# Mixture-of-experts block: expert rows placed in DRAM during attention, results scattered to their token

## The chip, the core and the metric

The kernel runs on one NeuronCore of a Trainium2 chip. The metric is the time of one execution on the device in microseconds (us). The engines are TensorE (PE, with its weight loads shown as PEld), VectorE (DVE), ScalarE (ACT), GpSimd (POOL) and SyncE (SP). SP, ACT and POOL issue DMAs, which all run on the core's 16 DMA engines.

## The reference, cut to what matters

A transformer block over 8 batches of 256 tokens (2048 tokens, width 256). First comes causal polynomial attention (16 heads, scores to the fourth power), then a second norm, and then a mixture of experts: 64 experts, 6 chosen for each token, beside a shared gated layer.

```
x = x + ga * attention(layernorm(x) * (1 + ca) + sa)
h = layernorm(x) * (1 + cb) + sb                    # called h2 in the kernel
probs = softmax(h @ gate_w.T); topk_w, topk_idx = top_k(probs, 6); topk_w /= sum(topk_w)
for each token t, each chosen expert e:             # 2048 * 6 = 12288 pairs
    y[t, e] = silu(h[t] @ w1[e].T) @ w2[e].T        # inner width 176
routed = sum_e topk_w * y ;  shared = (silu(h @ g.T) * (h @ u.T)) @ down.T
out = x + gb * (routed + shared)
```

## The kernel before

All data is fp32. The code is one program for each engine, ordered by hand and tied together by semaphores. It has four stages.

**Attention** is a loop over steps `h` (64 steps, two for each of 32 groups of heads, then `DRAIN` steps), written out on every engine. `due(h, lag)` says which batch b has a side task in step h: the task of batch b is placed at step 8b + lag. For every group POOL masks the squared scores (`causal`, line 1540); for every turn of two batches it scales the keys (1531, 1532); for every batch it applies the second modulation (`shift`, lines 338 and 340, lag 18), which makes h2. SP then stores h2 to `h2_dram`. At lags 22 to 25 DVE's `route` picks six experts for each token (a 0/1 `mask`) and adds up the counts (`cum`).

**Routing** runs after the last batch. The mask gives for every pair (token, expert) a slot in a list of 160 tiles of 128 slots, sorted by expert, each expert beginning at a new tile (`slot_i`). SP learns the expert of each tile (`e_of`). The inverse list, the token of each slot (`tok_of`), is made by one-hot products: for each of 16 token tiles, DVE (1384, 1387), ACT (1029, 1034) and POOL (1572) build one-hots, and PE multiplies them (749, `collect`).

**The expert stage** runs over the 160 tiles, 8 to a round (`RING`). For each tile POOL gathers 128 rows of h2 by token into `xg` (1587, behind a copy of the indices, 1596), PE turns them (766), DVE copies them to `xgT` (1405), PE multiplies by w1 (777), ACT applies silu (1049), PE multiplies by w2 (788), DVE copies to `yb` (1412, `PARTS` = 4 buffers), and ACT issues the store to `y_dram`, in slot order. SP loads w1 and w2 (176 KB each) for each tile into 8 buffers. Tiles behind the last used one do the same work, with the last expert's weights and token 0's row for every slot. PE's `step` is: turn tile g+1, inner product of tile g, outer product of tile g-2.

**The combine stage.** DVE first makes the weight of each choice (`weight`, 18 instructions, lines 1464 to 1467). PE computes the shared layer in four turns of 512 tokens: gate and up products in three chunks (829), each put through silu by ACT (1077) and multiplied by DVE (1459, `gated_up`), then the down product (837). For each of 16 token tiles POOL gathers six sets of 128 result rows (1609), DVE adds the six weighted sets to the shared result (1487) and applies gate and residual (1494, 1495), and SP stores the output.

Of the kernel before, what the change touches and what calls it, by code (L numbers as in the profile page):

```python
# [30 lines left out]
P = 128  # L31
# [10 lines left out]
SCALAR_HOTS, VECTOR_HOTS = 3, 1  # L42
# [3 lines left out]
DRAIN = 18  # L46
# [13 lines left out]
SLOT_TILES = -(-ROUTED_TILES // RING) * RING  # L60
SHARED = 352
# [6 lines left out]
for _name, _n in (("ident", P), ("centre", P), ("centre_swap", P), ("var", P), ("cos", N), ("sin", N),  # L68
                  ("one", 1), ("eps", 1), ("token", TILES), ("steps", TOK // P)):
    CST[_name] = (_at, _at + _n)  # L70
    _at += _n
# [4 lines left out]
for _name, _n in (("before", P), ("ones", P), ("exp_before", NEXP), ("exp_upto", NEXP),  # L76
                  ("tiles", SLOT_TILES), ("slots", P)):
    HST[_name] = (_at, _at + _n)
    _at += _n
# [3 lines left out]
def build(nc, x, w_qkv, w_out, ln_cols, gate_t, w1_t, w2_t, gu_t, down_t, c_t, wmod, cst, hst, out):  # L83
    with ExitStack() as ctx:
# [7 lines left out]
        h2_dram = nc.dram_tensor("h2_rows", [TOK, E], F32, kind="Internal").ap()  # L92
        y_dram = nc.dram_tensor("expert_rows", [SLOT_TILES * P, E], F32, kind="Internal").ap()

# [17 lines left out]
        slot_i = sb("slot_i", [P, TILES * 8], I32)  # L112
        slot_g = sb("slot_g", [P, TILES * 8], I32)
        slot_s = sb("slot_s", [P, TILES * 8], I32)
        col_g = sb("col_g", [P, TILES * 8])
        col_s = sb("col_s", [P, TILES * 8])
        tok_of = sb("tok_of", [P, SLOT_TILES], U32)
        n_col = sb("n_col", [NEXP, 1])
        n_cmp = sb("n_cmp", [NEXP, TILES])
        t_col = sb("t_col", [NEXP, 1])  # L120
        t_col16 = sb("t_col16", [NEXP, 1], F16)
        t_wide = sb("t_wide", [NEXP, P], F16)
        e_end = sb("e_end", [NEXP, 1])
        e_cmp = sb("e_cmp", [NEXP, SLOT_TILES], F16)
        e_row = sb("e_row", [1, SLOT_TILES])
        e_of = sb("e_of", [1, SLOT_TILES], I32)
# [19 lines left out]
        h2 = early("h2", [P, 2, TPB, E])  # L146
# [42 lines left out]
        pos1 = late("pos1", [P, TILES, NEXP])  # L189
        slot8 = late("slot8", [P, TILES, 8])  # L190
        hot_s = late("hot_s", [P, 2, TOPK, P], F16)
        col_now = late("col_now", [P, 2, TOPK])
        apart = late("apart", [P, 2, SCALAR_HOTS, P], F16)
        hot_g = late("hot_g", [P, 2, TOPK, SLOT_TILES], F16)
# [4 lines left out]
        ti = late("ti", [P, RING], U32)  # L199
        xg = late("xg", [P, RING, E])  # L200
# [5 lines left out]
        ki = late("ki", [P, TPG, TOPK], U32)  # L206
        acc = late("acc", [P, 2, E])
# [69 lines left out]
        s_h2d = [sem(f"h2_stored{i}") for i in range(2)]  # L277
# [9 lines left out]
        s_t = sem("expert_tiles")  # L287
        s_pos = sem("positions")
        s_e = sem("expert_of_tile_sum")
# [3 lines left out]
        s_hot = sem("one_hots")  # L293
        s_cols = sem("slot_columns_ready")
        s_pcol = sem("slot_column_copied")
        s_phot = sem("one_hots_of_gpsimd")
        s_apart = sem("distances_squared")
        s_ahot = sem("one_hots_of_scalar")
        s_hotm = sem("one_hots_used")
        s_tok = sem("token_of_slot")  # L300
# [4 lines left out]
        s_ti = sem("tile_indices")  # L305
# [5 lines left out]
        s_xT = sem("rows_turned_copied")  # L311
        s_m1 = sem("inner_product")
# [3 lines left out]
        s_ystored = sem("all_rows_stored")  # L316
        s_slots = sem("slots_ready")
        s_ki = sem("choice_indices")
        s_yg = [sem(f"choices_gathered{i}") for i in range(TPG)]
        s_share = sem("choice_shares")  # L320
        s_acc = sem("choices_summed")
        s_final = sem("rows_final")
        s_out = [sem(f"out_stored{i}") for i in range(2)]
# [18 lines left out]
        def bank_of(j, u):  # L342

            return (5, 6, 0, 1)[u] if j == 0 else (5, 6, 5, 6)[u]
# [1356 lines left out]
```

## Time and profile before

| | us |
|---|---|
| median of 3 runs | 813.94 |
| lowest and highest | 807.96, 817.28 |
| the profiled execution's own time | 810.27 |
| its span | 808.5 |

The span is the time from the first to the last recorded piece of work. Busy times are those in which an engine executed an instruction; semaphore waits, register instructions and DMA issues are not counted. The granted clock is that of TensorE, 1.00 being full speed.

### The profile page before, as it was taken

How to read it: one execution, taken by the hardware profiler on the slowest of the kernel's cores; microseconds unless marked ns; L12 is line 12 of the kernel's file. 1: busy time of each engine (PE TensorE's matmuls, PEld its weight loads, DVE VectorE, ACT ScalarE, POOL GpSimd, SP SyncE). 2: the span in 40 equal slices, each digit the busy share in tenths (PEclk: the TensorE clock that was granted, in tenths of full speed). 3: DMA queues.
4: the chain of work that ended last, by engine and by line, in shares of the span. 5: the costliest groups of instructions: out<-in, count | busy, mean ns of one | idle time of the engine just before them, and what ended most of it. 6: DMA issues, size and time to landing. Idle time of an engine off the chain costs nothing.

```text
span 808.5 us, 16086 instructions
## 1 busy us (share of the span) xinstructions
PE 637.9 (79%) x4209; PEld 484.8 (60%) x4209; DVE 413.9 (51%) x1028; ACT 220.6 (27%) x480; POOL 389.9 (48%) x573
## 2 busy tenths in 40 slices
PE   2999999998764357999999999999695997847320
PEld 2456666556543136998988888888595974414110
DVE  2457586786753794433433333333232359745453
ACT  2156557546531481121111111111111110000000
POOL 0024144352531376656556556555444217767774
PEclk9999999999985557999999999999989898987665
DMA  7001011101110544999999999999999843433332
GB/s 273 0 1 56 1 41 41 40 1 41 40 53 13 128 122 124 296 298 309 299 311 308 282 309 288 299 289 301 236 255 209 245 139 91 117 104 111 111 109 79
DMA packets 85728, 128.71 MB, mean 159 GB/s; under 512 B 12376, under 2 KB 61240, under 8 KB 85696
## 3 DMA queue, kind: packets, MB, share of 16 engines
q1 hardware_dynamic: 50368, 73.75, 29.6%
q0 software_dynamic: 12288, 33.57, 15.9%
q10 hardware_dynamic: 23040, 20.98, 8.0%
q8 instruction: 17, 0.28, 0.1%
q14 instruction: 15, 0.12, 0.0%
HBM read 103.06 MB, written 25.20 MB: 159 GB/s over the span
## 4 chain that ended last, share of the span: by engine, by line
PE 40%; POOL 16%; issue 13%; DVE 11%; DMA 9%; SPq 7%; ACT 2%; POOLq 1%; DVEq 0%; ACTq 0%
POOL yg L1609 11%; PE PS L777 10%; PE PS L788 8%; DMA w1b<-w_t 7%; SPq L418 3%; POOL xg L1587 3%; PE PS L488 3%; PE PS L604 2%; PE PS L766 2%; DVE hot_g L1387 2%; PE PS L627 2%; SPq L426 2%; SPq L422 2%; PE PS L500 2%; PE PS L509 1%
## 5 line engine op out<-in xcount | busy, mean ns | idle before, releaser
L1587 POOL DMA_INDIRECT xg<-h_rows,ti x152 | 149.6, 984 | 122.0 <-POOL ti L1596 95.1
L777 PE MATMUL PS<-xgT,w1b 128*88 128x128 f32 x1280 | 172.8, 279 | 19.0 <-DMA w1b<-w_t 17.8
L1412 DVE COPY yb<-PS 128x256 f32<-128x256 f32 x160 | 68.0, 425 | 219.2 <-PE PS L788 199.5
L777 PEld LDWEIGHTS PS<-xgT,w1b 128*88 128x88 f32 x1280 | 149.4, 160 | 29.1 <-issue 22.6
L788 PE MATMUL PS<-w2b,hx 88*128 88x256 f32 x640 | 166.1, 382 | 0.0
L1049 ACT ACTIVATE hx<-PS 88x256 f32<-88x256 f32 x160 | 60.8, 380 | 293.4 <-PE PS L777 290.2
L788 PEld LDWEIGHTS PS<-w2b,hx 88*128 88x128 f32 x640 | 109.8, 192 | 9.1
L1609 POOL DMA_INDIRECT yg<-expert_rows,ki x96 | 96.3, 1003 | 37.4 <-issue 24.4
L1540 POOL TENSOR_SCALAR_AFFINE_SELECT s<-s 128x512 f32<-128x512 f32 x64 | 41.3, 648 | 112.4 <-ACT s L932 110.7
L1405 DVE COPY xgT<-PS 128x256 f32<-128x256 f32 x160 | 66.6, 416 | 9.0 <-PE PS L766 8.0
L766 PE MATMUL PS<-cs,xg 128*128 128x128 f32 x320 | 62.9, 278 | 4.6 <-DMA xg<-h_rows,tok_of 4.5
L837 PE MATMUL PS<-down_sb,sact 128*128 128x256 f32 (+1 forms) x96 | 30.9, 495 | 36.2 <-DVE sact L1459 35.7
L766 PEld LDWEIGHTS PS<-cs,xg 128*128 128x128 f32 x320 | 45.6, 144 | 22.0 <-DMA xg<-h_rows,tok_of 5.2
L932 ACT ACTIVATE s<-PS 128x768 f32<-128x768 f32 x64 | 48.4, 810 | 34.3 <-PE PS L604 34.3
L1245 DVE TENSOR_TENSOR s<-s 128x1152 f32<-128x1152 f32 x32 | 49.3, 1541 | 10.8 <-POOL s L1540 10.4
L837 PEld LDWEIGHTS PS<-down_sb,sact 128*128 128x128 f32 (+1 forms) x96 | 24.1, 257 | 44.8 <-issue 33.2
L829 PE MATMUL PS<-h2T_all,gu_sb 128*128 (+3 forms) x96 | 42.6, 595 | 3.4 <-DVE sact L1459 2.8
L1487 DVE SCALAR_TENSOR_TENSOR acc<-yg,wk,acc 128x256 f32<-128x256 f32 x80 | 39.0, 487 | 7.3 <-DVE acc L1487 1.8
L1596 POOL COPY ti<-tok_of 128x1 uint32 x152 | 29.1, 191 | 24.8 <-PE PS L766 22.9
L627 PE MATMUL PS<-s,va 128*32 128x256 f32 x256 | 21.3, 404 | 17.9 <-DVE o_sb L1260 17.9
L488 PE MATMUL PS<-hT,wqkv_sb 128*128 128x512 f32 x64 | 32.4, 638 | 2.0 <-ACT hT L863 2.0
L829 PEld LDWEIGHTS PS<-h2T_all,gu_sb 128*128 128x128 f32 (+1 forms) x96 | 17.0, 181 | 26.7 <-issue 21.3
(155 smaller groups left out, 773.9 us busy)
## 6 DMA issues: line engine op xcount, KB each, us to landing
w1b<-w_t SPq DMA_DIRECT2D x160, 176.0 KB
w2b<-w_t SPq DMA_DIRECT2D x160, 176.0 KB
expert_rows<-yb ACTq DMA_DIRECT2D x160, 128.0 KB
mod_row<-modulation_rows SPq DMA_DIRECT2D x8, 512.0 KB, 4.2
xg<-h_rows,ti POOLq DMA_INDIRECT x152, 5.8
h_rows<-h SPq DMA_DIRECT2D x8, 256.0 KB, 2.2
out<-acc SPq DMA_DIRECT2D x16, 128.0 KB, 2.3
x_all<-x SPq DMA_DIRECT2D x1, 1536.0 KB, 12.2
```

Of the source, the lines that this page charges most:

```text
L488: last = mm(PS[:, bank_of(j, u), :], wqkv_sb[:, k, (u + 2) % 4 * P:((u + 2) % 4 + 1) * P], hT[:, j % 2, k, :], start=(k == 0), stop=(k == ...
L766: last = nc.tensor.transpose(PS[:, b, c * P:(c + 1) * P], xg[:, slot, c * P:(c + 1) * P], ident)
L777: last = mm(PS[0:IP, 4 + b, i * P:(i + 1) * P], w1b[:, slot, c, i * IP:(i + 1) * IP], xgT[:, b, c, :], start=(c == 0), stop=(c == EC - 1))
L788: last = mm(PS[:, 6 + b, 0:E], hx[:, slot % PARTS, i, :], w2b[:, slot, i, :], start=(i == 0), stop=(i == IC - 1))
L829: last = mm(PS[0:cn_, 2 * (i % 2) + which, :], gu_sb[:, k, w0:w0 + cn_], h2T_all[:, k, bass.ds(j * GROUP, GROUP)], start=(k == 0), stop=(k ...
L837: last = mm(PS[:, 4 + t, 0:E], sact[0:cn_, i, t * P:(t + 1) * P], down_sb[0:cn_, i, :], start=(i == 0), stop=(i == len(SH_CHUNKS) - 1))
L1049: a(hx[:, slot % PARTS, :, :].rearrange("p i n -> p (i n)"), PS[0:IP, 4 + b, 0:IC * P], ACT.Silu)\
L1245: v.tensor_tensor(m, m, m, ALU.mult).then_inc(s_s4, 1)
L1405: v.tensor_copy(xgT[:, b, :, :].rearrange("p c n -> p (c n)"), PS[:, b, 0:E]).then_inc(s_xT, 1)
L1412: v.tensor_copy(yb[:, part, :], PS[:, 6 + b, 0:E]).then_inc(s_yb, 1)
L1587: g.indirect_dma_start(out=xg[:, slot, :], out_offset=None, in_=h2_dram, in_offset=bass.IndirectOffsetOnAxis(ap=index, axis=0)).then_inc(s ...
L1609: g.indirect_dma_start(out=yg[:, b, k, :], out_offset=None, in_=y_dram, in_offset=bass.IndirectOffsetOnAxis(ap=ki[:, b, k:k + 1], axis=0))\
```

## The change

- **DRAM room.** `h2_dram` goes. Each expert has its own room in a DRAM tensor `x_dram` of 64 x 17 x 128 rows of W = 263 floats: 256 of h2, the token's six rows in rooms, and the number of its first result row. SP writes zeros to the first 128 rows of each room (8 DMAs, after the modulation rows).
- **During attention** DVE does `shift`. PE computes the positions of a batch (`positions`, three fp16 products, lag 27) and DVE turns them into rows (`slots`, lag 27). At lags 28 to 35 POOL issues 12 scatters for each batch (`scatter_x`), one for each of two token tiles and six choices; `DRAIN` grows from 18 to 30. `h2` has three buffers. The last batch's side work uses another PSUM bank. Subtracting the maximum of the logits is done by POOL batch by batch (`less_max`, lag 26).
- **Routing.** The one-hots and `collect` go. A few small operations on 64 x 160 give each tile its expert, its first row in the room, and which rows of it are repeated or empty. An expert's last tile reads the last 128 rows of its list, so rows can occur twice.
- **Expert stage.** ACT issues the load of a tile's 128 consecutive rows; SP only loads weights, with 8 register values read at once. DVE computes for each tile where its 128 result rows go (`destination`, three small operations), and POOL scatters them to `y_dram`, which is now ordered by token and choice. Rows that are repeated or empty get an index beyond the bounds and are left out. The 22 operations of the choice weights (`share`, `weight`) are spread over DVE's first 22 tiles.
- **Combine stage.** SP loads each token tile's 128 x 6 rows in one DMA of 768 KB; POOL applies gate and residual; ACT stores the output; four `acc` buffers.

The core of the diff:

```diff
+            def scatter_x(b, t, k):
+                at = 8 * (TPB * b + t) + k
...
+                pool.wait_ge(s_h2, b + 1)
+                pool.wait_ge(s_slots, b + 1)
+                g.indirect_dma_start(out=x_dram, out_offset=bass.IndirectOffsetOnAxis(ap=slot_i[:, at:at + 1], axis=0),
+                                     in_=h2[:, b % 3, t, :], in_offset=None).then_inc(s_xs[b % 3], 16)
...
-                if due(h, 18) is not None:
-                    shift(g, pool, due(h, 18))
+                if due(h, 26) is not None:
+                    less_max(due(h, 26))
+                for lag in range(28, 36):
+                    if due(h, lag) is not None:
+                        for n in range(3 * (lag - 28) // 2, 3 * (lag - 27) // 2):
+                            scatter_x(due(h, lag), n // TOPK, n % TOPK)
...
+            def destination(tile, slot, rnd):
+                at = bass.ds(tile, 1)
+                dve.wait_ge(s_xg[slot], 16 * (rnd + 1))
+                v.tensor_scalar(hit[:, slot, :], xg[:, slot, E:E + TOPK], row_all[:, at], None, ALU.is_gt)\
+                    .then_inc(s_hit, 1)
+                dve.wait_ge(s_hit, tile + 1)
+                v.tensor_reduce(rank[:, slot:slot + 1], hit[:, slot, :], AX_X, ALU.add).then_inc(s_rank, 1)
+                dve.wait_ge(s_rank, tile + 1)
+                v.scalar_tensor_tensor(out=dest[:, slot:slot + 1], in0=rank[:, slot:slot + 1],
+                                       scalar=xg[:, slot, E + TOPK:W], in1=row_base[:, at],
+                                       op0=ALU.add, op1=ALU.add).then_inc(s_dest, 1)
...
+            def scatter_y(tile):
+                pool.wait_ge(s_yb, tile + 1)
+                pool.wait_ge(s_dest, tile + 1)
+                g.indirect_dma_start(out=y_dram, out_offset=bass.IndirectOffsetOnAxis(ap=dest[:, tile % RING:tile % RING + 1], axis=0),
+                                     in_=yb[:, tile % PARTS, :], in_offset=None, bounds_check=TOK * TOPK - 1,
+                                     oob_is_err=False).then_inc(s_yd[tile % PARTS], 16)
...
+            def rows_of(at, slot):
+                act.dma_start(xg[:, slot, :], x_dram[bass.ds(at, P), :]).then_inc(s_xg[slot], 16)
...
+                for r in range(RING):
+                    tile = RING * q + r
+                    act.wait_ge(s_xt, tile - RING + 1)
+                    act.wait_ge(s_dest, tile - RING + 1)
+                    rows_of(start[r], r)
+                    inner_silu(tile - AHEAD, (r - AHEAD) % RING)
...
+            for part in range(PARTS):
+                sp.wait_ge(s_yd[part], 16 * (SLOT_TILES // PARTS))
+            for i in range(TILES):
+                if i >= TPG:
+                    sp.wait_ge(s_acc, i - TPG + 1)
+                sp.dma_start(yg[:, i % TPG, :, :].rearrange("p k f -> p (k f)"),
+                             y_dram[i * P * TOPK:(i + 1) * P * TOPK, :].rearrange("(p k) f -> p (k f)", k=TOPK))\
+                    .then_inc(s_yg[i % TPG], 16)
...
+            for i in range(TILES):
+                pool.wait_ge(s_acc, i + 1)
+                g.tensor_tensor(acc[:, i % TPG, :], acc[:, i % TPG, :], gate_row[:, i // 2, :], ALU.mult).then_inc(s_gate2, 1)
```

## Rows read from the trace of the kernel before

**Rows 1.** Busy time by stage: window, its length, then each engine's busy time.

```profile
138.00:230.00 92.00, 79.16 (x759) 53.08 (x758) 63.85 (x156) 51.96 (x100) 38.36 (x46) 0.96 0.11 35
357.00:570.00 213.00, 209.31 (x1434) 184.30 (x1433) 78.44 (x205) 39.15 (x103) 124.05 (x213) 1.00 0.97 299
570.00:661.00 91.00, 74.94 (x485) 66.99 (x484) 27.30 (x71) 12.92 (x34) 29.80 (x51) 0.92 0.89 224
661.00:808.50 147.50, 72.95 (x192) 40.98 (x192) 89.16 (x158) 7.16 (x12) 99.70 (x112) 0.75 0.35 101
```

**Rows 2.** The chain that ended last, from the end of routing to the experts.

```profile
307.63 2.99 DMA xg<-h_rows,tok_of
310.67 0.69 PE PS L766 x2
```

**Rows 3.** POOL in time: two masks in attention, two gathers: start, length, idle before.

```profile
137.75 1.34 POOL L1540 TENSOR_SCALAR_AFFINE_SELECT s<-s 128x512 f32<-128x512 f32 x2 [3.74 <-ACT s L932]
...
228.34 1.34 POOL L1540 TENSOR_SCALAR_AFFINE_SELECT s<-s 128x512 f32<-128x512 f32 x2 [3.19 <-ACT s L932]
...
308.88 0.95 POOL L1587 DMA_INDIRECT xg<-h_rows,tok_of  x1 [0.30 <-issue]
...
669.25 1.55 POOL L1609 DMA_INDIRECT yg<-expert_rows,ki  x1 [0.30 <-issue]
```

**Rows 4.** POOL and DVE at the same time in attention, and DVE alone.

```profile
220.36 1.27 POOL L338 TENSOR_TENSOR h<-h,mod_row 128x512 f32<-128x512 f32 x1
220.43 2.42 DVE L1245 TENSOR_TENSOR s<-s 128x1152 f32<-128x1152 f32 x1
189.65 1.36 DVE L1245 TENSOR_TENSOR s<-s 128x1152 f32<-128x1152 f32 x1 [1.00 <-POOL s L1540]
```

**Rows 5.** Expert stage, 340 to 540 us: DMA queues, then issues with time to landing.

```profile
q1 hardware_dynamic: 23056, 34.21, 54.9%
q0 software_dynamic: 4782, 13.06, 21.5%
q10 hardware_dynamic: 13858, 12.62, 19.8%
...
xg<-h_rows,ti POOLq DMA_INDIRECT x100, 5.6
```

**Rows 6.** The same for its end, 570 to 655 us.

```profile
q1 hardware_dynamic: 7926, 11.77, 47.5%
q0 software_dynamic: 1335, 3.63, 30.0%
...
xg<-h_rows,ti POOLq DMA_INDIRECT x26, 7.5
```

**Rows 7.** Groups of instructions by line: busy, mean ns of one, idle before them.

```profile
L1412 DVE COPY yb<-PS 128x256 f32<-128x256 f32 x160 | 68.0, 425 | 219.2 <-PE PS L788 199.5 <-DMA expert_rows<-yb 19.4
L1347 DVE TENSOR_REDUCE t_col<-n_cmp 64x1 f32<-64x16 f32 x1 | 0.2, 161 | 0.0
L1609 POOL DMA_INDIRECT yg<-expert_rows,ki x96 | 96.3, 1003 | 37.4 <-issue 24.4 <-POOL ki L1606 13.0
L1487 DVE SCALAR_TENSOR_TENSOR acc<-yg,wk,acc 128x256 f32<-128x256 f32 x80 | 39.0, 487 | 7.3 <-DVE acc L1487 1.8
L1466 DVE TENSOR_TENSOR ex<-ex,comb 128x1024 f32<-128x1024 f32 x6 | 7.3, 1224 | 0.2
L1137 DVE TENSOR_TENSOR x_all<-gated,x_all 128x512 f32<-128x512 f32 x8 | 5.5, 691 | 0.3
```

**Rows 8.** PE in time: two expert tiles' transposes, then one turn of the shared layer.

```profile
355.95 0.38 PE L766 MATMUL PS<-cs,xg 128*128 128x128 f32 x2
...
357.92 0.38 PE L766 MATMUL PS<-cs,xg 128*128 128x128 f32 x2
...
685.60 10.46 PE L829 MATMUL PS<-h2T_all,gu_sb 128*128 x24
...
699.86 7.14 PE L837 MATMUL PS<-down_sb,sact 128*128 128x256 f32 x24 [3.79 <-DVE sact L1459]
```

## Prediction: where the gain comes from, and what the scatters cost

> **What bounds the kernel now.** I first read the busy times by stage [rows 1] and then the chain that ended last, to find a different bound in each stage. In attention PE is busy 79 of 92 us and DVE 64; POOL has only 38 us of work. Routing, where DVE, ACT, POOL and PE make the one-hots, ends with a gather that lands at 310.6, and PE's first turn of expert rows is at 310.7 [rows 2]. From there to 570 PE is full (209 of 213 us) and so are the DMA engines (0.97). Within this stage the ACT column counts tiles, one silu each: 103 in 213 us, 2.07 us a tile. From 570 to 661 it is 34 tiles in 91 us, 2.68 a tile. Counting back, 23 tiles lie before 357, so about 126 tiles come before 570 and 34 after: these I read as the empty ones. The combine stage takes 147.5 us, of which POOL's gathers fill 96.3 busy plus 37.4 idle just before them [rows 7]: POOL bounds it, with PE at 73 us and DVE at 89.
>
> **Part 1, to the first expert tile.** The one-hots, their products and the gathers' start go, but 96 scatters come onto POOL, which executes in order. The trace has no scatter. The nearest row is a gather of the same 128 indices: 0.95 us with 0.30 us before it, 1.25 back to back, and 1.55 + 0.30 = 1.85 for one beside a busy DVE [rows 3]. So a scatter costs p between 1.25 and 1.85 us; I take 1.3, near the mean gather (1.003 + 0.30) [rows 7], since its waits are mostly satisfied. The first scatter stands at step 28, by the mask that was at 137.75 (group 14). From there POOL must do 18 masks at 1.34 = 24 us, one scaling of keys (four operations near 0.8, 3 us), the subtractions of the maximum (3 us), and 96p = 125 us: 155 us. POOL would end at 293 if it never waited. Per group that is 3 x 1.3 + 1.34 + 0.4 = 5.6 us, where a group took (228.34 - 137.75)/17 = 5.3 us [rows 3]. So POOL becomes the bound: attention grows by some 5 us, which is inside the same sum, because 45 of the 96 scatters stand behind the last mask. Where a group is slower than POOL, POOL still waits, and I give that 4 us: last issue at 297. Queued behind it on ACT are the row loads, which wait for all scatters. Landing, issue and landing again: 2.99 us each as the first gather shows [rows 2], plus one for registers: 304. Against 310.7 this is **-7 us**. The whole routing stage is gone, but POOL's queue takes its place. Bounds: p = 1.25 gives 299, p = 1.85 gives 357.
>
> The rest of this part costs nothing: zeroing the rooms is 64 x 128 x 1052 B = 8.6 MB while DMA is idle (share 0.11), 30 us at 299 GB/s [rows 1], long before the first scatter; the third norm on waits for scatters of three batches ago, which POOL has behind it by two steps or more;  `shift` on DVE is two operations of 0.69 [rows 7] and `slots` some 1.5 us, together 3 us for each batch of four groups (21 us), on a DVE busy 64 of 92 us; uncovered it would be 8 x 3 = 24 us. It also removes POOL's two-input operations, beside which DVE's took 2.42 us instead of 1.36 [rows 4].
>
> **Part 2, the expert stage.** Moving loads from POOL to ACT and stores from ACT to POOL moves no bytes. In packet time [rows 5] weights (q1) fill 0.549 of the period of 2.07, 1.14 us a tile, gathered rows (q0) 0.215, 0.44 us, and results (q10) 0.198, 0.41 us: 1.99 together. PE's own work is 1.97 us, the distance of two tiles' transposes with PE busy in between [rows 8]. After the change rows are 1052 B; by bytes against weights (134 KB to 360 KB) or against the gather, 0.42 to 0.45 us. The scatter writes 12288 of 126 x 128 rows in used tiles, 0.76 of them, so 0.33 (or 0.43 if left-out rows cost the same). Sum 1.89 to 2.02, and packets filled 0.96 of the time before; I take a period of 2.03: 102 tiles x 0.04 = -4 us. In the empty tiles the gather of one row 128 times costs 0.30 x 85/26 = 0.98 us, more than twice its price before, and with weights at 0.475 x 2.68 = 1.27 and results at 0.41 the sum is 2.66 [rows 6]; now they read 128 different rows and write none: 1.27 + 0.43 = 1.7, under PE's 1.97. 34 x 1.98 = 67 us instead of 91: -24.
> Against that, DVE. Three small operations that wait for each other and for the row load are 0.16 each plus hops, 0.6 in all; with two copies of 0.43 that is 1.45 us a tile, hidden under PE; uncovered it would be 0.6 on each of 160 tiles, 96 us. For the first 22 tiles an operation of 1.22 us is added [rows 7]: 2.7 a tile, and DVE sets the pace: 24 tiles in 66 us instead of 48, +18. Expert stage: 350 + 18 - 4 - 24 = 340, **-10 us**.
> The Trainium skill (DMA: Bandwidth & Descriptors, How a descriptor splits into AXI transactions) speaks against the rows of 1052 B: they do not start on a 256 B boundary, so bytes below the start are fetched too. As an estimate from that page, some 128 B more per row would make 0.43 into 0.48 and the period 2.07, 4 us on the sum; no row here has such a start.
>
> **Part 3, combine.** 96 gathers at 1.39 ((96.3 + 37.4)/96) become 16 loads of 768 KB, at the expert stage's 299 GB/s 2.6 us each [rows 1]: off the path. The 18 weight operations (22 us) are gone from its head. What is left is PE and DVE taking turns. PE needs 10.5 us for gate and up and 7.1 for down [rows 8]; DVE's six additions are 6 x 0.52 = 3.1 us a tile, each `gated_up` 0.65 to 0.69, as other operations of 128x512 [rows 7]. DVE's order is combine, gated_up, combine, gated_up, combine, gated_up, combine, so from the start of one down product to the next: down and first gate/up chunk 10.6, silu 0.6, gated_up 0.65, then twice combine and gated_up 7.5: 19.6. First turn 12.3, three turns 59, last turn 1.8 + 4 x 3.1 = 14.2, then POOL's gate and residual (0.65 each, half of 1.27 [rows 4]) and the store, 4.5: 90. If POOL's two operations hold DVE for their length, as 2.42 against 1.36 shows [rows 4], it is up to 103. Between the two I take 96, since part of POOL's work falls where DVE waits: against 148 that is **-52 us**. All this is at full clock, as PE had from 357 to 570; in the combine stage of before it was 0.75 on average, with PE busy half of the time [rows 1]. PE will be busy nine tenths of a turn; if it stayed at 0.75, 17.6 us of products would become 23.5, +20 us in all.
>
> The Trainium skill (GPSIMD Engine Reference, Specifications) says the same of the SBUF interfaces that POOL shares with DVE: they collide when a DVE instruction has two SBUF inputs. By that rule, which the row bears out, the stage would tend to 103.
>
> **Sum.** -7 - 10 - 52 = -69: 808.5 becomes 739.5 in span. The profiled execution (810.27) lies 3.7 under the median of 813.94; from the median the result is 745.
>
> **Rivals.** (a) The y scatters pace the experts. `copy_y` waits for the scatter four tiles back; copy, hop, 1.0 us of issue and landing must fit four periods: period = (landing + 1.6)/4. With 5.6 us (the gather's median [rows 5]) this is 1.8, hidden; with 7.5 [rows 6] it is 2.28, +0.25 on 136 tiles: 779. For: ACT's stores already stalled DVE for 19.4 us [rows 7]. The same form holds for ACT's loads, only four tiles ahead. Against: less is in flight. Chance 0.2. (b) POOL is dearer in attention, p = 1.6: +29, 774. Chance 0.15. (c) Slower: a scatter to DRAM costs POOL over 2.0 us. 69/96 = 0.72 on top of 1.3 is the break-even; beyond it POOL also paces the tiles. At p = 2.4 the start moves by 106 and 136 tiles by 0.4 each: about 905. For: no row shows a scatter, and `bounds_check` is new. Against: gathers of equal size never passed 1.55 + 0.30 where I looked. Chance 0.08. (d) DVE and PE overlap better than I think and p = 1.25: 728. Chance 0.15. (e) No effect because the bound merely moved to POOL everywhere: needs p near 2.0, chance 0.03. My forecast: 0.39.
>
> **The numbers.** Predicted 745. The range 715 to 790 leaves out (c), (e) and the mixture of (a) and (b), about 0.2. Over 1% is what a measurement of this kernel can tell from no change (its runs lie 1.1% apart). Faster 0.88, same 0.03, slower 0.09.
>
> **What would show it.** POOL: scatters near 1.0 us with 0.3 between, the last one near 297; PE's first turn at 304; DVE full in the first 24 tiles; 2.0 us a tile to the end without the slow last 34; a combine stage near 96 us with turns of 20 to 22. Wrong it would be if scatters took 1.6 us or more, or if DVE's yb copies waited for them throughout.

## The result, and the profile after

The changed kernel takes 761.62 us (median of 4 runs, 757.72 to 766.26); the kernel before, run beside it, takes 815.61. The ratio is 0.9355, with a 95% interval of 0.9269 to 0.9442. The prediction said 745, so the direction was right, the size was 17 us off, and the value lies in the range of 715 to 790.

First the busy times by stage of the changed kernel, to be laid beside [rows 1]. The columns are the window, its length, the busy time of PE, PEld, DVE, ACT and POOL, then the granted clock, the DMA share and GB/s. The stages are attention, experts, combine.

```profile
138.00:254.00 116.00, 96.14 (x826) 64.24 (x825) 74.93 (x195) 55.72 (x106) 88.95 (x94) 0.85 0.23 79
323.00:675.00 352.00, 326.89 (x2240) 288.91 (x2240) 230.70 (x822) 62.12 (x161) 158.26 (x158) 0.99 0.86 252
675.00:764.50 89.50, 64.95 (x192) 36.33 (x192) 58.52 (x109) 7.15 (x12) 25.85 (x35) 0.91 0.47 164
```

In spans of the profiled executions (808.5 before, 764.5 after) the account is as follows; each stage ends where the next begins, and the boundaries of the kernel before are those of the prediction.

| stretch | before | predicted | after |
|---|---|---|---|
| start of the expert stage | 310.7 | 304 | 323.1 |
| expert stage | 350 | 340 | 352 |
| combine to the end | 148 | 96 | 89.4 |

So nearly the whole gain is the combine. The start of the experts moved the wrong way, and the expert stage did not get shorter in this trace. Two things must be kept in mind with this table. First, the start of 310.7 is that of the second tile: PE's first transposes of the kernel before are at 309.11, so the start moved by 14.0 us rather than 12.4, and the expert stage before took 351.6 us:

```profile
309.11 0.69 PE L766 MATMUL PS<-cs,xg 128*128 128x128 f32 x2 [3.61 <-DMA xg<-h_rows,tok_of]
```

Second, the trace of the changed kernel is of the slowest of its four runs (766.26 us, 4.6 above their median), and that of the kernel before lies 5.3 under the median of 815.61. So the stages add up to 44 us of the 54 by which the medians differ. Two later runs that leave the expert stage as it is have it at 343 and 345 us, so its length here is known to some 9 us only.

What happened at the start is in the chain that ended last (start, length, what): the last scatter, its landing, the first load of rows, PE.

```profile
312.20 0.96 POOL expert_inputs L1559
313.16 0.31 issue
313.47 7.18 DMA expert_inputs<-h,slot_i
...
320.85 2.13 DMA xg<-expert_inputs
322.98 0.14 issue
323.12 0.99 PE PS L775 x3
```

The last scatter is issued at 313.5, not 297, and lands after 7.2 us, not 3. The price of most scatters was as predicted, 0.96 us and 0.3 before it. 17 of the 96 took 1.25 us or more, up to 2.16, 13 us more in all, and each of them ran while DVE executed an operation with two tensor inputs (start, length, idle before, POOL and then the DVE operation beside the long one):

```profile
142.49 1.33 POOL L1542 TENSOR_SCALAR_AFFINE_SELECT s<-s 128x512 f32<-128x512 f32 x2
143.98 2.16 POOL L1559 DMA_INDIRECT expert_inputs<-h,slot_i  x1 [0.16 <-issue]
146.44 0.96 POOL L1559 DMA_INDIRECT expert_inputs<-h,slot_i  x1 [0.30 <-issue]
...
143.93 1.36 DVE L1278 TENSOR_TENSOR s<-s 128x1152 f32<-128x1152 f32 x1 [1.01 <-POOL s L1542]
```

Next the expert stage. PE's waits in it, 375:655 (engine, line, what it waited for, us, times, longest):

```profile
PE PS L775 <- DMA xg<-expert_inputs: 18.0, 17, 2.7
PE PS L786 <- DVE xgT L1416: 1.3, 4, 0.5
```

In the kernel before, PE did not wait for rows between 357 and 661 us, only 17.8 us for weights. The reason for the new waits stands in the chain, at a place where ACT begins a round of eight tiles: it reads eight register values one after the other (line 1044), and only then issues the row load on which the chain then hangs.

```profile
491.17 0.04 ACT hx L1040
...
491.58 0.55 ACTq L1044
...
492.15 0.15 ACTq L1044
...
493.73 0.15 ACTq L1044
...
494.19 0.03 issue
494.23 5.62 DMA xg<-expert_inputs
```

From 491.2 to 494.2 ACT issues no load. A load is issued four tiles (some 8 us) before its use; after the gap some 5 us are left, and the landing takes 5.2 us in the median. That is a reading of one trace; the experiments test it.

Last the combine: groups by line (busy, mean ns of one, idle before), and PE in time. The additions L1509 answer to L1487 in [rows 7], the products to [rows 8].

```profile
L1509 DVE SCALAR_TENSOR_TENSOR acc<-yg,wk,acc 128x256 f32<-128x256 f32 x80 | 44.2, 553 | 2.9
L1593 POOL TENSOR_TENSOR acc<-acc,gate_row 128x256 f32<-128x256 f32 x16 | 11.6, 726 | 57.4 <-DVE acc L1509 57.4
```

```profile
687.34 5.46 PE L847 MATMUL PS<-down_sb,sact 128*128 128x256 f32 x24 [1.40 <-DVE sact L1498]
692.64 10.46 PE L839 MATMUL PS<-h2T_all,gu_sb 128*128 x24
705.29 5.46 PE L847 MATMUL PS<-down_sb,sact 128*128 128x256 f32 x24 [2.19 <-DVE sact L1498]
```

A turn of 512 tokens takes 705.29 - 687.34 = 17.95 us; 19.6 to 22 was predicted.

### The profile page after: what moved, and what is told of

Its sections match the earlier page's. It is cut to its first block, busy times and chain, and to the rows that moved or that the text cites. A ratio compares the mean times of both kernels' runs of the same rounds, so it can differ in the third digit from the quotient of the medians.

```text
span 764.5 us, 15811 instructions
## 1 busy us (share of the span) xinstructions
PE 619.0 (81%) x4135; PEld 469.8 (61%) x4135; DVE 471.2 (62%) x1416; ACT 197.6 (26%) x417; POOL 350.7 (46%) x381
## 4 chain that ended last, share of the span: by engine, by line
PE 45%; DVE 19%; DMA 14%; issue 9%; POOL 5%; ACTq 4%; ACT 3%; POOLq 0%; SPq 0%; DVEq 0%
DMA xg<-expert_inputs 12%; PE PS L786 10%; PE PS L797 7%; DVE acc L1509 4%; POOL expert_inputs L1559 4%; ACTq L1044 4%; PE PS L500 3%; PE PS L775 3%; PE PS L839 3%; PE PS L847 2%; PE PS L634 2%; PE PS L657 2%; PE PS L521 2%; PE PS L512 2%; PE PS L522 1%
## 5 line engine op out<-in xcount | busy, mean ns | idle before, releaser
L1583 POOL DMA_INDIRECT choice_rows<-yb,dest x160 | 160.5, 1003 | 202.9 <-DVE yb L1435 187.3
L786 PE MATMUL PS<-xgT,w1b 128*88 128x128 f32 x1280 | 169.5, 276 | 4.9 <-DVE xgT L1416 4.8
L1559 POOL DMA_INDIRECT expert_inputs<-h,slot_i x96 | 105.7, 1101 | 26.6 <-issue 25.2
L775 PEld LDWEIGHTS PS<-cs,xg 128*128 128x128 f32 x320 | 43.4, 143 | 75.0 <-issue 31.8
L1278 DVE TENSOR_TENSOR s<-s 128x1152 f32<-128x1152 f32 x32 | 44.0, 1376 | 14.6 <-POOL s L1542 13.8
L1509 DVE SCALAR_TENSOR_TENSOR acc<-yg,wk,acc 128x256 f32<-128x256 f32 x80 | 44.2, 553 | 2.9
L1426 DVE SCALAR_TENSOR_TENSOR dest<-rank,xg,row_base 128x1 uint32<-128x1 f32 x160 | 35.4, 221 | 16.9
L1593 POOL TENSOR_TENSOR acc<-acc,gate_row 128x256 f32<-128x256 f32 x16 | 11.6, 726 | 57.4 <-DVE acc L1509 57.4
L1421 DVE TENSOR_SCALAR hit<-xg,row_all 128x6 f32<-128x6 f32 x160 | 36.9, 231 | 0.0
L657 PEld LDWEIGHTS PS<-s,va 128*32 128x32 f32 x256 | 6.1, 115 | 45.9 <-issue 44.5
```

Of the source, the lines that this page charges most:

```text
L775: last = nc.tensor.transpose(PS[:, b, c * P:(c + 1) * P], xg[:, slot, c * P:(c + 1) * P], ident)
L786: last = mm(PS[0:IP, 4 + b, i * P:(i + 1) * P], w1b[:, slot, c, i * IP:(i + 1) * IP], xgT[:, b, c, :], start=(c == 0), stop=(c == EC - 1))
L1509: ins = v.scalar_tensor_tensor(out=acc[:, t, :], in0=yg[:, t, k, :], scalar=wk[:, k, i:i + 1], in1=src, op0=ALU.mult, op1=ALU.add)
L1559: g.indirect_dma_start(out=x_dram, out_offset=bass.IndirectOffsetOnAxis(ap=slot_i[:, at:at + 1], axis=0), in_=h2[:, b % 3, t, :], in_offse ...
L1583: g.indirect_dma_start(out=y_dram, out_offset=bass.IndirectOffsetOnAxis(ap=dest[:, tile % RING:tile % RING + 1], axis=0), in_=yb[:, tile % ...
```

## Experiments

All times are medians. "After" is the changed kernel (761.6). "Last mask" is the start of the last mask of attention, 229.0 in the kernel before and 253.3 in the changed one. These stage times come from one trace each, and they vary: traces of other runs with the same attention code have the last mask at 231.0 and 232.4 (as before) and at 253.2, 255.2 and 255.4 (as changed). A difference under some 3 us between two traces shows nothing by itself.

### Where the expert stage's gain went: rows six tiles ahead

```diff
-            AHEAD = RING // 2
+            AHEAD = 6
...
-            for r in range(AHEAD, RING):
+            for r in range(RING - AHEAD, RING):
                 inner_silu(SLOT_TILES - RING + r, r)
```

The first round of ACT's loop is written out, since its waits would count below one.

> The changed kernel with ACT issuing the load of a tile's rows six tiles ahead of its silu, not four (the ring of eight row buffers stays; the first round is written out). In the changed kernel TensorE waits 19.6 us, in 18 waits, for rows in 375:670, mostly just after ACT's reading of eight register values (a gap of 2.7 to 3.2 us every eight tiles). Theory A: the rows go out too late after that gap, so two more tiles of lead (4 us) take most of these waits away: the expert stage goes from 352 us to 334 to 342, the time from 762 to 745 to 752, and the waits for rows fall under 5 us. Rival B: the loads are late because the DMA queues are full (share 0.9 of 16 engines), and issuing them earlier only lets them wait in the queue: time within 3 us of 762, the waits for rows stay over 12 us, the landing of the row loads grows from 5.2 us by as much as they are issued earlier.

Measured: 743.85 us (ratio to the kernel before 0.914, interval 0.9098 to 0.9181). The expert stage runs from 322.9 to 651, 328 us instead of 352. PE's waits in 375:655:

```profile
PE PS L786 <- DVE xgT L1420: 2.1, 4, 1.3
PE PS L839 <- DVE yb L1439: 0.6, 1, 0.6
PE PS L786 <- DMA w1b<-w_t: 0.3, 1, 0.3
```

The waits for rows are gone. Beside each other the same window of the changed kernel and of this one: the ACT column counts the tiles, 100 and 108 in 215 us, 2.15 and 1.99 us a tile.

```profile
375.00:590.00 215.00, 200.85 (x1399) 178.30 (x1398) 133.94 (x506) 37.82 (x100) 99.12 (x101) 1.00 0.92 275
```

```profile
375.00:590.00 215.00, 212.62 (x1509) 194.50 (x1510) 142.00 (x547) 40.86 (x108) 106.82 (x109) 1.00 0.96 294
```

PE is full and the DMA engines carry more (0.96 against 0.92), so the queues had not been the limit. Theory A holds, and by slightly more than it asked (18 us of time for 10 to 17). The 24 us between the two traces are too many, since that trace of the changed kernel lies 4.6 us over its median: against the other two runs with four tiles of lead (343 and 345 us, waits for rows 12.0 and 12.1 us) it is 15 to 17.

### Is it ACT's reading of the registers?

```diff
                 start = starts(flat[:, bass.ds(2 * RING * q + RING, RING)])
+                start = starts(flat[:, bass.ds(2 * RING * q + RING, RING)])
```

> The changed kernel (rows four tiles ahead) with ACT reading the eight register values of a round twice in each round of its loop: nothing else is added. Theory A: it is this reading (a gap of 2.7 to 3.2 us on ACT each eight tiles), of which the four tiles of lead hide nothing more, that makes rows late: each of 19 rounds gets longer by nearly a whole reading, the expert stage goes from 352 us to 385 to 410, the time to 795 to 822, with TensorE's waits for rows at 55 us or more. Rival B: the waits are from full DMA queues, and ACT's reading lies in time that is free: the stage stays under 360 us, the time under 772.

Measured: 822.7 us (one run). The expert stage goes from 326.8 to 729.6: 403 us, 51 more than with one reading, in 19 rounds 2.7 us each, near the 2.3 us that lie between the first and the last piece of line 1044 in the chain (491.58 to 493.88). Two details went otherwise than A said: PE's waits for rows rose only to 33.6 us in 380:725, and 24.1 us more showed as waits for DVE's copy of the turned rows; and its clock was granted at 0.95 in 450:550. The stage lies in A's range, the time 0.7 us above it. With four tiles of lead nothing of the second reading was hidden.

```profile
PE PS L775 <- DMA xg<-expert_inputs: 33.6, 17, 2.9
PE PS L786 <- DVE xgT L1417: 24.1, 17, 1.5
```

### What the empty tiles had cost before

```diff
-            v.tensor_copy(tok_of[:, :], PS[:, 3, 0:SLOT_TILES]).then_inc(s_tok, 1)
+            v.tensor_scalar(tok_of[:, :], PS[:, 3, 0:SLOT_TILES], C("token")[:, 0:1], None, ALU.max).then_inc(s_tok, 1)
```

> The kernel before, with the token that each slot gathers raised to at least the slot's partition number, so that empty slots gather 128 different rows in place of the one row 0 (a few slots with small tokens read another row than theirs, which changes values and no amount of work). Theory A: the empty tiles of the kernel before were slow because 128 reads of one same row are slow to serve (q0 took 0.98 us of the 16 engines for a gather of an empty tile against 0.44 for a full one), and nearly all that the change won in the expert stage is that: the expert stage falls by 15 to 24 us, the time from 814 to 790 to 800. Rival B: the empty tiles were bound by the weights' queue or by engines as the others are; the gather's price falls and the time stays within 4 us of 814.

Measured: 795.39 us (ratio 0.9768, interval 0.9715 to 0.9821). The expert stage falls from 351 us (PE's first transposes at 309.1, last product at 660) to 332 (311.8 to 643); the run with half of the gathers, below, has the expert stage of the kernel before at 345. The 18 us of time between the medians are clear of that. DMA queues for its end, 560 to 640 us, to be laid beside [rows 6]:

```profile
q1 hardware_dynamic: 9339, 13.86, 55.1%
q10 hardware_dynamic: 5679, 5.17, 20.2%
q0 software_dynamic: 1570, 4.29, 16.2%
...
xg<-h_rows,ti POOLq DMA_INDIRECT x32
```

A gather of an empty tile now takes 0.162 x 80/32 = 0.41 us of the 16 engines, where it took 0.98. Theory A. PE's waits for weights fell with it from 17.8 us in 357:661 to 3.7, so it was the weights that PE had waited for while the slow gathers ran. One small edit to the kernel before gives nearly all that the change could gain in this stage: the changed kernel with six tiles of lead stands at 328, 4 us below this one.

### The first stretch: scatters, the shift's move, the order of the slots

With one scatter in six (each token's first choice):

```diff
                         for n in range(3 * (lag - 28) // 2, 3 * (lag - 27) // 2):
-                            scatter_x(due(h, lag), n // TOPK, n % TOPK)
+                            if n % TOPK == 0:
+                                scatter_x(due(h, lag), n // TOPK, n % TOPK)
```

> The changed kernel with only 16 of the 96 scatters of rows into the experts' rooms (each token's first choice alone); so that no undefined rows are read, every tile reads the first rows of its expert's room, and the combine reads rows of the input in place of the results: the output is another one, the work behind the scatters the same in kind. Theory A: the scatters are what stretches attention: with 1 in a group and not 6 the masks go back to 5.3 us a group (last mask at 225 to 232, not 252.7), and with no tail of 45 scatters the experts start at 262 to 285. Rival B: the stretch comes from the order of the positions and slots on TensorE and VectorE, which stays: last mask at 243 to 252, experts at 270 to 290.

Measured: 734.8 us (one run), last mask 244.3, last scatter 281.1, experts at 290.9. The last mask lies in rival B's range and the start of the experts 0.9 us above it, but the scatters had a part as well: of the 24.3 us by which the last mask had slipped, taking most of them away gave back 9.0. The rest of what they cost is behind the masks: the last issue is 32.4 us earlier, the experts start 32.2 earlier. Three more single runs split the rest. In the first VectorE's shift goes back to GpSimd, where it was before:

```diff
-                    shift(v, dve, due(h, 18))
...
+                if due(h, 18) is not None:
+                    shift(g, pool, due(h, 18))
```

> The kernel with 16 of 96 scatters, with the shift of the normed rows (two operations a group of tokens, 0.7 and 1.0 us, 0.7 and 1.3 us in the kernel before on GpSimd) moved back from VectorE to GpSimd. With the few scatters the last mask came at 244.3 us: 9 of the 25 us by which attention had grown were the scatters', some 15 are still unexplained. Theory A: VectorE, which got the shift, holds TensorE up (its products with the masked scores wait 20.4 us for VectorE's heads): last mask at 237 to 241. Rival B: it is the order of positions and slots: last mask within 1.5 us of 244.3. Rival C: neither.

In the second `slots` stand one half step later:

```diff
-                if due(h, 27) is not None:
-                    slots(due(h, 27))
+                if due(h, 28) is not None:
+                    slots(due(h, 28))
```

> The kernel with 16 of 96 scatters, with VectorE's slots one half step later. In the kernel with few scatters VectorE still waits 11.9 us in four waits for TensorE's position counts. Theory B (order): these waits go and the last mask comes at 232 to 239 instead of 244.3. Theory A (VectorE's added work) or C (neither): within 3 us of 244.3, as the same edit took 2.7 us from the last mask of the changed kernel.

The third has both.

> The kernel with 16 of 96 scatters, with both edits: the shift back on GpSimd and the slots one half step later. If the scatters, the shift's move and the order of the slots are all that stretched attention, the last mask is back near the 228.3 us of the kernel before: 228 to 233. If something else stretches it (the position counts themselves on TensorE, or its lower granted clock, 0.90 in this stretch against 0.96 before), it stays at 235 or later.

Measured, last mask: 237.1 with the shift on POOL (theory A of that run), 244.8 with the later slots (A or C), 235.3 with both (something else stretches it). The times are 736.0, 735.15 and 724.08 us. With the shift on POOL the experts start 8.2 us earlier than with the few scatters alone (282.7 for 290.9) and the time is still 1.2 us longer: the expert stage took 360 us for 351, which the edit does not touch and nothing here explains. The masks of the changed kernel, of the few scatters, with the shift moved and with both (ns min/median/max, first and last start):

```profile
L1542 POOL TENSOR_SCALAR_AFFINE_SELECT s<-s x64: 633/639/1027, 53.0 to 253.3; 128x512 f32<-128x512 f32 x64
```

```profile
L1542 POOL TENSOR_SCALAR_AFFINE_SELECT s<-s x64: 627/637/1080, 52.9 to 244.3; 128x512 f32<-128x512 f32 x64
```

```profile
L1541 POOL TENSOR_SCALAR_AFFINE_SELECT s<-s x64: 627/637/1031, 53.2 to 237.1; 128x512 f32<-128x512 f32 x64
```

```profile
L1541 POOL TENSOR_SCALAR_AFFINE_SELECT s<-s x64: 627/637/1025, 53.0 to 235.3; 128x512 f32<-128x512 f32 x64
```

So of 24.3 us, 9.0 are the scatters and 7.2 the shift's move to VectorE, each from one trace. The 1.8 us between the last two are within what equal attention code varies by, so no part is shown for the order of the slots. 6.3 us are left over against the trace of before, 2.9 against the latest of its three. In 138:235 of the last kernel TensorE's granted clock is 0.91 (it was 0.96 in [rows 1], 138 to 230, and 1.00 is its level of 2.4 GHz); the positions and slots are still there. Which of these makes what is left was not tried.

The same later slots in the full changed kernel:

> The changed kernel with VectorE doing a group's slots one half step later (28 half steps behind the group instead of 27), so that it no longer meets TensorE's position counts of the same half step, which TensorE issues behind its projection work. Theory A: VectorE's waiting for the positions (14.0 us in four waits in 138:254 of the changed kernel) is what stretched attention from 5.3 to 6.8 us a group, above what the scatters do: these waits fall under 3 us, the last mask comes at 245 to 249 instead of 252.7, and the time falls by 3 to 7 us. Rival B: the stretch is GpSimd's (scatters in front of the masks), and the time that VectorE no longer waits for the positions it waits elsewhere: last mask within 1.5 us of 252.7, time within 2 us of the changed kernel.

Measured: 757.56 us (ratio to before 0.9329, interval 0.9279 to 0.9379), 4.1 us under the median of after. The last mask comes at 250.6, 2.7 us earlier, and the experts at 321.7, 1.4 earlier; VectorE's waits for the positions fell from 14.0 to 6.6 us, and its waits for the masks rose from 8.6 to 11.6. The mask lies between the theories' ranges, but two later kernels with the same later slots have it at 254.0 and 252.1, within the 253.2 to 255.4 of the kernels without: a gain by the order of the slots is not shown. The expert stage was shorter as well (343 us for 352) though the edit does not touch it, so most of the difference in time is not shown to be the edit's, and the intervals of the two ratios overlap.

### The landing of the last scatter

The loads of the shared expert's weights and the gate rows moved behind the experts' weights in SP's program:

```diff
-            sp.dma_start(gu_sb[:, :, :], gu_t.rearrange("(c p) n -> p c n", p=P)).then_inc(s_ws, 16)
...
             for part in range(PARTS):
                 sp.wait_ge(s_yd[part], 16 * (SLOT_TILES // PARTS))
```

> The changed kernel with SyncE issuing the loads of the shared expert's weights and of the gate rows (four loads, used only in the combine) behind the experts' weights, not in front of the second round of them and so not while the last scatters and the first rows land. Theory A: these loads crowd the engines in 300:322 and hold back the last scatter's landing (7.2 us) and the first rows: TensorE's first transpose of the experts comes at 318 to 321 instead of 323, and the time falls by 2 to 5 us. Rival B: the experts' own first weights (eight tiles) fill the engines for as long anyway: start within 1 us of 323, time within 2 us. If the loads are missed at the combine instead, its first product starts late and the time is up to 5 us longer.

Measured: 755.95 us (ratio 0.9286, interval 0.9248 to 0.9325). Its chain at the same place:

```profile
315.44 2.57 DMA expert_inputs<-h,slot_i
...
318.23 2.25 DMA xg<-expert_inputs
320.48 0.14 issue
320.62 0.67 PE PS L775 x2
```

The landing takes 2.57 us, where it took 7.18. Attention came out 2 us longer in this execution (last scatter 315.4), so from the last issue to PE's first turn it is 5.2 us in place of 9.6: 4.4 us gained by taking 1 MB gate rows and 1 MB of weights out of the way. Theory A for this place. Of the 5.7 us in the medians, 4.4 have a place; the expert stage was again 7 us shorter, which the edit does not explain, and the interval of the ratio overlaps that of the changed kernel. The landing's price is shown by the chain, a gain in the whole time is not.

### What set the combine before

```diff
-                for k in range(TOPK):
+                for k in range(3):
                     g.indirect_dma_start(out=yg[:, b, k, :], out_offset=None, in_=y_dram,
```

VectorE reads `yg[:, t, k % 3, :]`.

> The kernel before with 3 gathers of results for each tile of tokens in place of 6; VectorE uses each of the three twice (so the output is another one) and does as much as before. Theory A: GpSimd's gathers alone set the pace of the combine of the kernel before (147.8 us), and what lies under them is TensorE's pace: the combine falls to 90 to 105 us, the time to 765 to 775. Rival B: the chain of VectorE's six operations and GpSimd's turn-taking over the buffers sets it: the combine stays over 120 us, the time over 785.

Measured: 767.85 us (one run); the combine takes 657.6 to 766.1, 108.5 us instead of 147.8. Theory A, missed by 3.5 us at its upper end in the stage, met in the time. Half of the gathers give 39 of the 58 us that the change won here. PE in time, one turn:

```profile
704.17 10.46 PE L829 MATMUL PS<-h2T_all,gu_sb 128*128 x24
720.02 7.92 PE L837 MATMUL PS<-down_sb,sact 128*128 128x256 f32 x24 [5.39 <-DVE sact L1459]
727.78 10.46 PE L829 MATMUL PS<-h2T_all,gu_sb 128*128 x24
```

A turn is 23.6 us, in the changed kernel 17.95. The down products take 7.9 us here and 5.5 there, at a mean granted clock of 0.84 and 0.91 in the stage, and PE waits 5.4 us for `gated_up`, there 2.2: gate and residual have left VectorE. Of the 19 us that still lie between this run and the changed kernel, the three turns make 14.8 (674.8 to 743.5 us for 687.3 to 741.2). The head, in which VectorE still makes the choices' weights here, makes 4.9: the first down product comes after 16.8 us for 11.9. What the later gathers, the weights and the gate each cost was not tried alone.

### Together

> The changed kernel with three edits at once: rows issued six tiles ahead, VectorE's slots one half step later, the shared expert's weights loaded behind the experts'. Alone they gave 743.9, 757.6 and 756.0 us against 761.6. By their stages in the profiles: the six tiles of lead took 24 us from the expert stage, the late slots 2.7 us from the last scatter's issue, the late weights 4.4 us from the stretch between the last scatter's issue and TensorE's first transpose. Theory A, three separate places: 735 to 739. Rival B, the two small ones were mostly the expert stage's own spread from one execution to another (its length fell by 7 to 9 us in both, where neither edit touches it), which the lead has already taken: 740 to 744.

Measured: 742.21 us (ratio 0.9119, interval 0.9053 to 0.9185), so rival B by the time. Two traces suggest why: the experts start at 319.1 (3.8 us earlier than with six tiles ahead alone, 322.9) and take 326.5, but the combine takes 94.1 where it took 91.3. PE's weight load waits 2.3 us in it for the gate rows, which now come late (PEld's wait, us, times, longest):

```profile
PEld PS L839 <- DMA gate_row<-modulation_rows: 2.3, 1, 2.3
```

In these two traces the start was gained and most of it given back at the other end. In the next kernel, which has the gate rows just as late, this wait is 1.0 us and the combine takes 89.7, so the 94.1 is not the late rows' alone.

Last, VectorE's operations for the choices' weights spread over twice as many tiles, beside the three edits:

> The same three edits, and VectorE's 22 operations for the shares of the choices put on every second of the first 44 tiles, not on each of the first 24. In the changed kernel VectorE is busy 19.4 of 20 us in 345:365 and 365:385 and TensorE only 18.0 and 18.3. Theory A: VectorE bounds these tiles and TensorE loses about 4 us there; spread out, the work fits beside TensorE's 2.05 us a tile: TensorE is busy over 19.5 of 20 us in both windows and the time falls by 2 to 4 us against the three edits alone. Rival B: the operations only cost where they are, and longer in total, since they stand in the way for 44 tiles: within 1.5 us of the three edits alone or slower.

```diff
-            AHEAD = 3 * RING + 2
+            AHEAD = 6 * RING + 2
...
+                if g % 2 == 1 and g < 2 * SHARES:
+                    if g > 1:
+                        dve.wait_ge(s_share, g // 2)
+                    share(g // 2 + 1)
```

Measured: 735.63 us (ratio 0.9041, interval 0.8977 to 0.9106), the fastest that was run: 26 us under the changed kernel, 79 under the one before. The same two windows of the three edits alone, then of this kernel:

```profile
345.00:365.00 20.00, 18.12 (x117) 14.88 (x116) 19.44 (x49) 3.30 (x9) 9.15 (x9) 1.00 0.82 244
365.00:385.00 20.00, 18.67 (x126) 15.96 (x125) 17.86 (x55) 3.41 (x9) 9.75 (x10) 1.00 0.84 244
```

```profile
345.00:365.00 20.00, 20.00 (x144) 18.17 (x143) 18.54 (x57) 3.79 (x10) 10.31 (x11) 1.00 0.97 285
365.00:385.00 20.00, 18.18 (x118) 16.31 (x118) 15.17 (x47) 3.04 (x8) 9.09 (x9) 0.91 0.88 259
```

In the first window theory A is seen: TensorE goes from 18.1 to 20.0 us, with 10 tiles for 9. In the second it is not: there TensorE's granted clock fell to 0.91, after a window in which it had been busy throughout. Over the whole expert stage the edit gave 2 us (324.6 for 326.5). The rest of the 6.6 us in the medians is at other places (experts 1.5 us earlier, combine 89.7 for 94.1), where it has no reason to act, and stays open. The intervals of the two ratios overlap, so what is shown of this edit is the first window, not the 6.6 us.

## Why the prediction was right or wrong

**Start of the experts, -7 predicted, +12.4 measured (+14.0 from PE's true first turn at 309.1, which the prediction read as 310.7): wrong in sign.** The price of a scatter was nearly right: 96 x 1.101 us and 26.6 us idle are 132 us, for 125; without the long ones beside DVE, 13 us in all, it would have been less. The term that failed is "I give that 4 us" for POOL's waits within attention. It was resting on attention keeping its 5.3 us a group, which made POOL with 5.6 the bound. The added work for DVE was costed at nothing ("on a DVE busy 64 of 92 us"), since it fits by its busy time; but an engine that is 70% busy and in the chain of each group is not free, and the group took 6.8 us (252.74 - 136.71 over 17). With one scatter in six it still took 6.3 ((243.6 - 136.7)/17). POOL waited 13.3 us for masks that were not there, 9 more than given. 7 and 9 make nearly all of the 16.5 us by which the last scatter was late. The bound named for uncovered work, 8 x 3 = 24 us, was the right one to keep in view: the shift's move alone measured 7.2, in one trace. The landing was the other miss: 3 us were taken from a gather in an empty machine, and it was 7.2, since SP had been let go to fill the queues with weights; 2.6 us with the shared expert's loads out of the way.

**Expert stage, -10 predicted, +2 measured in the trace of the changed kernel (-7 and -5 by the two other runs with this stage): one term missing.** In part 2 ACT's row loads were taken as free ("Moving loads from POOL to ACT ... moves no bytes"). No bytes, but eight register reads in a row, 2.7 us each round, with four tiles of lead to hide them: 18 us of time, as the run with six tiles shows (15 to 24 in the stage, by the trace it is held against). The single terms behind it were: used tiles 2.03 predicted, 2.15 measured, and 1.99 with the missing term taken away; the first 24 tiles 2.7 a tile by the sum of DVE's operations, 2.4 to 2.55 measured (its copies to `xgT` start at 350.81, 353.19 and 355.74): each added operation took its 1.22 us and VectorE was the bound, as said, but instructions of it that do not wait for each other overlap by some 0.08 us in the records, where the prediction gave each a hop, so the loss of 18 us was over twice too much (27 copies to `xgT` begin from 323.8 to 383.7, 2.3 us a tile, which is 55 us for 24 tiles where 66 was predicted and 48 is without loss); the empty tiles 1.98 predicted, 2.18 in 590:675 (39 in 85 us). Without the missing term the stage is 328, 12 under the predicted 340. The empty tiles' price was read rightly: the gather of one row 128 times did it, and cost 19 us. Rival (a) had the right form for the wrong queue. VectorE waited only 4.9 us for y scatters:

```profile
L1435 DVE COPY yb<-PS 128x256 f32<-128x256 f32 x160 | 67.8, 424 | 74.3 <-PE PS L797 69.3 <-DMA choice_rows<-yb,dest 4.9
```

but its closing sentence, "the same form holds for ACT's loads, only four tiles ahead", is the stall that was found. It had no price there; a lead of four periods of 2.05 us less a landing of 5.6 from [rows 5] leaves 2.6 us, too little for the 3.0 us in which ACT issues no load (491.2 to 494.2).

**Row width.** The rows' queue in 340 to 540 us took 21.7% for 91 tiles of the changed kernel, 0.48 us a tile:

```profile
q10 hardware_dynamic: 13035, 12.19, 21.7%
```

By bytes it had been 0.42 to 0.45. The estimate that the prediction worked out from the Trainium skill (DMA: Bandwidth & Descriptors, How a descriptor splits into AXI transactions) was 0.48, and the trace agrees. Only this width was run, so the alignment as its cause is not shown.

**Combine, -52 predicted, -58 measured: right in the mechanism, in the size by two misses that cancel.** POOL's gathers were the largest part of the bound (39 of the 58 us for half of them), and PE and DVE in turns were below them. The terms: a turn of 17.95 us for 19.6 to 22, since the down products took 5.46 us, where [rows 8] had 7.14 at a granted clock of 0.76 (699.8 to 707); the prediction took that row and called its sum one at full clock. Three turns are 5 us under the sum for it. The end is 5 us over it: from the start of the last down product to the end of the span it is 23.3 us (741.2 to 764.5) for 18.7, above all since the last tiles of additions follow each other at 3.51 us and not at 3.1, beside POOL's operations. So 89.4 lies next to the 90 of the prediction's sum by luck. The feared collision of POOL's two operations with DVE is there but small: the additions take 553 ns for 487, 80 x 0.066 = 5 us in all, and POOL's take 726 for the 650 expected. The trace agrees in direction with the Trainium skill's rule on the SBUF interfaces that GpSimd shares with VectorE (GPSIMD Engine Reference, Specifications), with 553 ns for 487; the 103 us that came of giving the whole of POOL's time to it did not come. The clock went from 0.75 to 0.91, full until the last turn.

**Sum.** +12.4 + 2 - 58.5 = -44 in the traces, -54 in the medians, against -69. The mechanism held for the combine, three quarters of the forecast gain (52 of 69). The error, apart from the landing, is two stretches of work that was "hidden": one on DVE in attention, one on ACT in the expert stage.

## What to carry to other kernels

Work that fits into an engine's idle time is free only if it doesn't stand in front of something that another engine waits for: ask, for each added instruction, what is behind it in its queue, register reads included, and compare the lead of each load with landing plus the longest gap of the queue that issues it. When slots of a list are padded, let the padding point to different rows. Prices of products should be taken from rows at the clock that the changed stage will have.

## What the runs showed of the hardware

- A scatter of 128 rows of 1052 B to DRAM holds GpSimd for 0.96 us, and 0.3 us pass to the next. Beside a two-input operation of VectorE it took up to 2.16 us; all 17 of 96 scatters that took 1.25 us or more ran beside one. A scatter of 128 rows of 1024 B takes 1.00.
- Rows that a scatter leaves out by their index cost nearly nothing on the DMA engines. DMA queues of the changed kernel in 600 to 670 us, where some 32 tiles are empty: q0, the scatters, has 3.8%, 0.08 us a tile, against 13.0% and 0.29 us a tile in 340 to 540.

```profile
q0 software_dynamic: 1536, 0.62, 3.8%
```

- 128 reads of one and the same row took 0.98 us of the 16 engines, of 128 different rows 0.41 (in 560 to 640 us of the kernel before with distinct rows, in which some tiles are used ones, at 0.43 in [rows 5]).
- Reading eight register values held ACT's queue for 2.3 us by the chain, 0.55 us for the load and 0.22 us for each value. A second reading lengthened each round by 2.7 us (403 us for 352, in 19 rounds), or by up to 3.2 against the shorter stage of 343.
- TensorE's granted clock in attention fell from 0.96 to 0.85 of its level of 2.4 GHz, in a stage in which it waits more between its products than before; with one scatter in six it was 0.90.
